# Full attention by key columns instead of by query rows, in the first two attention layers of an eight-layer kernel

## The diff under test

In the two attention phases `column_attention_phase` takes the place of `attention_phase`, and four heads (a quad) are worked on together. Row scores (a unit is one head and 128 queries) are computed only for the row's lowest value. That value, in two bf16 parts, is turned by TensorE, copied, and put by DMA as two more rows beneath the 48 of q, against rows of minus ones beneath k. Then the scores are computed again by key columns: a step is 128 keys by 512 queries for each of the four heads. Two heads share one tile of q and of k, in rows 0 to 63 and 64 to 127. ScalarE takes the exponential straight from PSUM into `pT`; a column of ones beside v gives the sums. Column scores, turned lowest values and turned outputs share a ring of three banks; row scores use four banks, the sums one. The product of a step with v is in two parts of half the queries, one before the next step's last column, one after. For L0 the bias is constant beyond a distance: it comes in by the exponential's bias operand where it is far, and by three bf16 matmuls with the identity where it is near, and GpSimd prepares it. `spread` lays the units evenly over the steps. The closing phase turns O back first and has one product instead of four stacks.

```diff
--- before.py
+++ after.py
@@ -289,21 +289,18 @@
         if buckets is not None:
             onehot, rel_bias, vec_dram = buckets
             n_buckets = rel_bias.shape[0]
-            rb, oh, vec = sb("rb", [n_buckets, heads]), sb("oh", [n_buckets, 2 * L]), sb("vec", [heads, 2 * L])
-            table_loaded, vec_done, vec_ready = sem("table_loaded"), sem("vec_done"), sem("vec_ready")
+            rb, oh, vec, above = sb("rb", [n_buckets, heads]), sb("oh", [n_buckets, 2 * L]), sb("vec", [heads, 2 * L]), sb("above", [heads, 2 * L])
+            table_loaded, vec_done, vec_ready, above_ready = sem("table_loaded"), sem("vec_done"), sem("vec_ready"), sem("above_ready")
         block = ctx.enter_context(nc.Block())
         n_loads = 3 + (3 if biases else 0)
 
         def split(eng, n):
 
             eng.wait_ge(full_ready[n], BANKS)
-            source = full[n][:].rearrange("p (t n) -> p t n", n=P)
-            if n == 0 and buckets is not None:
-                source = source[:, :, ::-1]
-            by_tile = [x[:].rearrange("p (t n) -> p t n", n=P) for x in (part[n][0], rest[n])]
-            eng.tensor_copy(by_tile[0], source).then_inc(parts_ready[n], 1)
+            source = full[n][:, ::-1] if n == 0 and buckets is not None else full[n][:]
+            eng.tensor_copy(part[n][0][:], source).then_inc(parts_ready[n], 1)
             eng.wait_ge(parts_ready[n], 1)
-            eng.tensor_tensor(by_tile[1], source, by_tile[0], ALU.subtract)
+            eng.tensor_tensor(rest[n][:], source, part[n][0][:], ALU.subtract)
             eng.drain()
             eng.tensor_copy(part[n][1][:], rest[n][:]).then_inc(parts_ready[n], 1)
             eng.wait_ge(parts_ready[n], 2)
@@ -327,8 +324,8 @@
                     sp.dma_start(dram[j], part[n][p][:]).then_inc(stored, 16)
             if buckets is not None:
 
-                sp.wait_ge(vec_ready, 4)
-                sp.dma_start(vec_dram, vec[:]).then_inc(stored, 16)
+                sp.wait_ge(above_ready, 1)
+                sp.dma_start(vec_dram, above[:]).then_inc(stored, 16)
                 n_stored += 1
             sp.wait_ge(stored, 16 * n_stored)
 
@@ -379,6 +376,9 @@
                 dve.tensor_copy(nbq[:, 1:2], bcol[:, 1:2])
             dve.drain().then_inc(nb_ready, 1)
             split(dve, 0)
+            if buckets is not None:
+                dve.wait_ge(vec_ready, 4)
+                dve.tensor_scalar(above[:], vec[:], vec[:, 2 * L - 1:2 * L], None, ALU.subtract).then_inc(above_ready, 1)
 
         @block.gpsimd
         def _(pool):
@@ -1398,6 +1398,461 @@
                 body(n)
 
 
+Q4 = 4
+FAR = 6 * P
+NP_NEAR = 3
+NEAR = 2 * P
+HALF = 64
+COLUMN_ORDER, UNIT_ORDER = (0, 2, 1, 3), (1, 0, 3, 2)
+
+
+def column_attention_phase(nc, S, name, heads, causal, operands, v_sb, O, w_out, bias_rows=None):
+
+    D = E // heads
+    AUG, K_ROWS = NP3 * D, NP3 * D + 2
+    QUADS, HALVES = heads // Q4, L // BANK
+    PER = BANK // P
+    N_HALF, NU = QUADS * HALVES, PER * Q4
+    BIASES, PT, LOWS, RING = 2, 3, 4, 3
+    steps = [(H, kt) for H in range(N_HALF) for kt in range(PER * (H % HALVES + 1) if causal else NT)]
+    units = [(H, PER * (H % HALVES) + qt, hh) for H in range(N_HALF) for qt in range(PER) for hh in UNIT_ORDER]
+    first_step = [min(n for n, s in enumerate(steps) if s[0] == H) for H in range(N_HALF)]
+    last_step = [max(n for n, s in enumerate(steps) if s[0] == H) for H in range(N_HALF)]
+
+    def first_col(n):
+
+        H, kt = steps[n]
+        return max(0, P * kt - BANK * (H % HALVES)) if causal else 0
+
+    def far_cols(n):
+
+        H, kt = steps[n]
+        return min(BANK, max(0, FAR - P * kt - BANK * (H % HALVES))) if bias_rows is not None else 0
+
+    def near_cols(n):
+
+        H, kt = steps[n]
+        return (far_cols(n), min(BANK, max(0, FAR + NEAR - P * kt - BANK * (H % HALVES)))) if bias_rows is not None else (0, 0)
+
+    def n_keys(qt):
+        return P * (qt + 1) if causal else L
+
+    def spread():
...
+    ahead, unit_end = spread()
+    TAIL = 4
+    rows_at = {n: [] for n in range(-1, len(steps) + TAIL)}
+    out_at = {n: [] for n in range(-1, len(steps) + TAIL)}
+    for H in range(N_HALF):
+        rows_at[-1 if NU * (H + 1) <= ahead else 1 + next(n for n in range(len(steps)) if unit_end[n] >= NU * (H + 1))].append(H)
+    for H in range(N_HALF):
+        out_at[next(n for n in range(min(last_step[H] + 3, len(steps) + 1), len(steps) + TAIL) if not rows_at[n] and not out_at[n])].append(H)
+
+
+    ring = [("rows", H) for H in rows_at[-1]]
+    for n in range(len(steps) + TAIL):
+        if n < len(steps):
+            ring += [("column", (n, hh)) for hh in COLUMN_ORDER]
+        ring += [("rows", H) for H in rows_at[n]] + [("out", H) for H in out_at[n]]
+    place = {x: k for k, x in enumerate(ring)}
+    columns_before = {x: sum(y[0] == "column" for y in ring[:k]) for k, x in enumerate(ring)}
+
+    with ExitStack() as ctx:
+        sb, sem, ps = phase_tools(nc, ctx, name)
...
+        def tile_of(g, hh):
+            return 2 * g + hh // 2
+
+        def half_of(hh, n):
+            return slice(HALF * (hh % 2), HALF * (hh % 2) + n)
+
+        def column_use(n, hh):
+            return n * Q4 + COLUMN_ORDER.index(hh)
+
+        def ring_bank(what, x):
+            return 4 + place[what, x] % RING
+
+        @block.sync
+        def _(sp):
+            def load_bias(g):
...
+        @block.gpsimd
+        def _(pool):
+            for b in range(2, heads // 2):
+                pool.memset(kT[b][:], -1.0).then_inc(other_minus_ones, 1)
+            pool.memset(v[:], 1.0)
+            pool.drain()
+            pool.tensor_copy(v[:, :, :, 0:D], v_sb[:].rearrange("p t (h d) -> p t h d", d=D)).then_inc(v_ready, 1)
+            if bias_rows is not None:
+                pool.wait_ge(zoned, 1)
+                for g in range(QUADS):
+                    for hh in UNIT_ORDER:
+                        h, b = Q4 * g + hh, g % BIASES * Q4 + hh
+                        pool.wait_ge(near_ready[b], 16 * (g // BIASES + 1))
+                        pool.tensor_copy(bias[b][:, 0:FAR - 1], bias[b][:, FAR - 1:FAR].broadcast_to([P, FAR - 1])).then_inc(filled, 1)
+                    for hh in range(Q4):
+                        h, b = Q4 * g + hh, g % BIASES * Q4 + hh
+                        x, to = bias[b][:, FAR:FAR + NEAR], near_parts[h]
+                        pool.tensor_scalar(far[:, h:h + 1], bias[b][:, FAR - 1:FAR], -1.0, None, ALU.mult).then_inc(far_ready, 1)
+                        pool.tensor_copy(to[:, 0, :], x).then_inc(parted, 1)
+                        pool.drain()
+                        pool.tensor_tensor(near_rest[:], x, to[:, 0, :], ALU.subtract)
+                        pool.drain()
+                        pool.tensor_copy(to[:, 1, :], near_rest[:]).then_inc(parted, 1)
+                        pool.drain()
+                        pool.tensor_tensor(to[:, 2, :], near_rest[:], to[:, 1, :], ALU.subtract).then_inc(parted, 1)
+                        pool.drain()
+
+        @block.tensor
+        def _(pe):
+            def ring_free(what, x):
+
+                if place[what, x] < RING:
+                    return
+                was, y = ring[place[what, x] - RING]
+                if was == "column":
+                    pe.wait_ge(p_ready, column_use(*y) + 1)
+                if was == "rows":
+                    pe.wait_ge(row_copied, y + 1)
+                if was == "out":
+                    pe.wait_ge(turned_copied, y + 1)
+
+            def unit(u):
+
+                H, qt, hh = units[u]
+                g, rows_of = H // HALVES, half_of(hh, AUG)
+                b, m = tile_of(g, hh), n_keys(qt)
+                pe.wait_ge(qk_ready[b], 64)
+                if u >= 2:
+                    pe.wait_ge(lows, u - 1)
+                for j in range(0, m, BANK):
+                    mm = pe.matmul(ps[:, 2 * (u % 2) + j // BANK, 0:min(BANK, m - j)], qT[b][rows_of, qt * P:(qt + 1) * P], kT[b][rows_of, j:min(j + BANK, m)], start=True, stop=True)
+                    if j + BANK < m:
+                        yield
+                mm.then_inc(scored, 1)
+                yield
+
+            def column(n, hh):
+
+                H, kt = steps[n]
+                g, hf = divmod(H, HALVES)
+                b, a, rows_of = tile_of(g, hh), first_col(n), half_of(hh, K_ROWS)
+                if n == first_step[H]:
+                    pe.wait_ge(rows_in, 16 * Q4 * (H + 1))
+                ring_free("column", (n, hh))
+                out, diagonal = ps[:, ring_bank("column", (n, hh)), :], causal and kt // PER == hf
+                nb, ne = near_cols(n)
+                mm = pe.matmul(out[:, a:BANK], kT[b][rows_of, kt * P:(kt + 1) * P], qT[b][rows_of, hf * BANK + a:(hf + 1) * BANK], start=True,
+                               stop=not diagonal and ne == nb)
+                if ne > nb:
+                    at, h = nb + BANK * hf - (FAR - P * kt), Q4 * g + hh
```

(219 more changed lines are left out.)

88 lines of the change are left out of this document (added).

## The program it belongs to

```python
# L0, per sequence: x [1024, 128]
q, k, v = proj(wq, bq), proj(wk, bk), proj(wv, bv)            # [16 heads, 1024, 8]
scores = jnp.einsum('bhqd,bhkd->bhqk', q, k) / np.sqrt(HEAD_DIM)
attn = jax.nn.softmax(scores + bias[None], axis=-1)           # bias[h, query, key] from 32 buckets of key - query
out = jnp.einsum('bhqk,bhkd->bhqd', attn, v)
return jnp.einsum('blc,dc->bld', out.transpose(0, 2, 1, 3).reshape(Bx, Lx, C), wo) + bo
# L1: the same without biases, with scores = where(tril, scores, -inf)
# between and after: x = _layernorm(x + layer(x)) with a windowed transformer, a spectral mixing,
# a routed attention, a mixture, a window attention and another windowed transformer
```

## Baseline

| | us |
|---|---|
| median of 3 runs (range) | 3242.14 (3237.42 to 3243.74) |
| span of the profiled execution, slowest core | 3237.9 |
| spans of the other cores | 3222.7 to 3232.9 |
| first attention phase, about 51 to 345 us of the span | 294 |
| second attention phase, about 776 to 986 us of the span | 210 |
| busy over the whole span: PE, DVE, ACT, POOL | 2608.9, 2130.9, 1951.3, 828.3 |

### Its profile

How to read it: one execution, slowest core, us unless ns; L and a number is a source line. 1 busy time by engine, 2 the same in 40 slices (tenths; PEclk the granted TensorE clock), 3 DMA queues, 4 the chain that set the end, 5 groups by cost and what they waited for, 6 DMA issues and landing times. The chain is left out here.

```text
span 3237.9 us, 53443 instructions; the slowest of 8 cores (3222.7 to 3237.9 us)
## 1 busy us (share of the span) xinstructions
PE 2608.9 (81%) x17024; PEld 1827.9 (56%) x17024; DVE 2130.9 (66%) x6060; ACT 1951.3 (60%) x4650; POOL 828.3 (26%) x797
## 2 busy tenths in 40 slices
PE   6999587874995234699999999979448989989896
PEld 3555366662554122366666666656336777777775
DVE  4999477665993999267777777622335666666664
ACT  4999376753881232267777777623216777777773
POOL 1000245421000488100000000000035555555550
PEclk7999799996996666589999999989658999999997
DMA  3222100001000122211011101010020000000000
GB/s 99 68 67 63 64 1 1 1 1 52 17 20 18 39 78 78 54 28 28 16 28 28 29 14 35 1 53 1 17 78 2 27 28 13 23 15 27 8 1 4
DMA packets 77087, 99.27 MB, mean 31 GB/s; under 512 B 11181, under 2 KB 60890, under 8 KB 75610
## 3 DMA queue, kind: packets, MB, share of 16 engines
q1 hardware_dynamic: 76554, 95.33, 10.2%
q0 software_dynamic: 256, 0.52, 0.1%
HBM read 70.73 MB, written 25.10 MB: 30 GB/s over the span
## 5 line engine op out<-in xcount | busy, mean ns | idle before, releaser
L578 PE MATMUL l2a_att_ps<-l2a_att_kT,l2a_att_qT 68*128 68x512 f32 (+3 forms) x1536 | 579.3, 517 | 18.2 <-DMA l2a_att_kT<-l2a_k_node 18.2
L578 PEld LDWEIGHTS l2a_att_ps<-l2a_att_kT,l2a_att_qT 68*128 68x128 f32 x1536 | 275.1, 199 | 232.5 <-issue 202.0
L652 ACT ACTIVATE l2a_att_other<-l2a_att_ps 128x512 f32<-128x512 f32 (+3 forms) x384 | 184.7, 490 | 243.6 <-PE l2a_att_ps L578 243.6
L713 DVE TENSOR_TENSOR l2a_att_s<-l2a_att_ps,l2a_att_other 128x512 f32<-128x512 f32 (+3 forms) x384 | 208.5, 555 | 155.4 <-ACT l2a_att_other L652 151.9
L718 DVE CUSTOM_DVE_ANT_0 l2a_att_s<-l2a_att_s,mask 128x128 f32<-128x128 f32 (+7 forms) x256 | 194.2, 759 | 34.8 <-issue 1.4
L1285 DVE CUSTOM_DVE_ANT_0 l3f_layers_s<-l3f_layers_ps,l3f_layers_mask 128x160 f32<-128x160 f32 x384 | 108.8, 321 | 145.8 <-PE l3f_layers_ps L1127 139.5
L641 ACT ACTIVATE l2a_att_s<-l2a_att_s,l2a_att_least 128x128 f32<-128x128 f32 (+7 forms) x256 | 197.8, 773 | 0.0
L548 POOL COPY l2a_att_weight<-l2a_weight 128x16 f32<-128x16 f32 x16 | 10.6, 665 | 691.6 <-PE l2a_att_ps L609 691.5
L1247 ACT ACTIVATE l3f_layers_s<-l3f_layers_s,l3f_layers_low 128x160 f32<-128x160 f32 x384 | 160.3, 418 | 16.0 <-DVE l3f_layers_low L1285 14.5
L1076 PE MATMUL l3f_layers_ps<-l3f_layers_wqkv,l3f_layers_hT 128*128 128x512 f32 x288 | 157.2, 687 | 14.8 <-DMA l3f_layers_wqkv<-in_L_ffn_Wqkv 14.1
L1148 PE MATMUL l3f_layers_ps<-l3f_layers_v,l3f_layers_pT 128*128 128x64 f32 x768 | 142.5, 268 | 31.6 <-ACT l3f_layers_pT L1261 30.3
(11 more groups left out here) (531 smaller groups left out, 6819.2 us busy)
## 6 DMA issues: line engine op xcount, KB each, us to landing
l0a_att_bias<-l0a_vec SPq DMA_DIRECT2D x16, 960.0 KB
l3f_layers_wqkv<-in_L_ffn_Wqkv SPq DMA_DIRECT2D x6, 1536.0 KB, 6.6
l2a_q<-l2a_route_q_stage SPq DMA_DIRECT2D x8, 1024.0 KB, 5.3
l2a_k<-l2a_route_k_stage SPq DMA_DIRECT2D x8, 1024.0 KB, 5.3
l2a_att_qT<-l2a_q SPq DMA_DIRECT2D x16, 512.0 KB
l2a_att_kT<-l2a_k SPq DMA_DIRECT2D x16, 512.0 KB
l2f_w<-in_L_ffn_W SPq DMA_DIRECT2D x2, 2048.0 KB
l3f_layers_wo<-in_L_ffn_Wo SPq DMA_DIRECT2D x6, 512.0 KB, 4.3
```

The source lines that it names most:

```text
L578: mm = pe.matmul(banks[:, c, 0:w], qT[b][0:K, at:at + P], kT[b][0:K, c * L + k0:c * L + k0 + w], start=True, stop=True)
L652: act.activation(other[:, use % 2, 0:w], unit_banks(use)[:, 1, 0:w], ACT.Copy).then_inc(other_ready, 1)
L713: dve.tensor_tensor(x[:, k0:k0 + w], banks[:, 0, 0:w], other[:, use % 2, 0:w], ALU.min).then_inc(unit_read, 1)
```

## Expected

All three engines were taken as full before, TensorE as the limit after, at 235 us for the first stage. 3242 less 54 (first attention) and 70 (second) is 3118 us; stated as 3115, range 3055 to 3185.

## On the chip

The kernel now needs 7.4% more time.

The changed kernel is slower: median 3521.2 us (3480.61 to 3682.7, 4 runs) against 3240.05 us (3237.42 to 3243.74, 4 runs); the ratio is 1.0737, 95% interval 1.0662 to 1.0812, about 239 us. The median lies above what this ratio gives because the ratio leaves disturbed runs out.

A forecast was written before the change was run, and what follows sets the result against it.

The forecast's parts named there:

- All three engines get less work: First attention: VectorE falls from 278 us to about 170, ScalarE from 282 to 180, TensorE from 283 to 197 before changes.
- the changes between kinds of matmul: TensorE, first attention: some 0.3 us for a job before, more changes now; stage taken as 235 us against a 197 sum.
- TensorE's price of a matmul: Attention phases: a further matmul of 512 columns costs some 0.21 us; 54 us for the first phase's 256 row-score matmuls.
- The slower outcome that was named: Attentions: waits leave TensorE at the lower clock or four heads' matmuls don't overlap; about 3330 us, slower has chance 0.08.
- Overlap of two heads in row halves: Attention matmuls: four heads not overlapping was named as one way to end slower, about 3330 us.
- The start of a phase: First attention: about 5 us more at its start, where GpSimd fills the far bias before the first minimum.
- The pace of a step: First attention: 3.7 us for each of 64 steps, 235 for the stage, with TensorE as the limit.
- the 54 and 70 to be saved: First attention saves 54 us; the second, causal one saves 70, taking 140 us instead of 210.

## Review

### Why the prediction was wrong

**The main cause.** The forecast was 3115 us, 125 less than before; the kernel took 281 us more by the medians (239 by the ratio). The score matmuls went from 128 rows of the array, 80 of them zeros, to 48 and 50, while the transposes over 128 rows fell away. TensorE's granted clock then fell from 0.98 and 0.97 to between 0.58 and 0.69 in the two attention phases, mostly 1.2 GHz. With the same kernel and the scores over all 128 rows, the clock in the two working stretches (from the first score matmul by key columns to the last product) was 0.94 and 0.92, and they took 299 and 179 us instead of 422 and 250. These 194 us are the most of the 237 that the two phases had lost. The kernel as a whole went to 3348 us only, 1.028 of the kernel before (1.0258 to 1.0302), because filling the added rows, and the loads that wait for it, put the start of the two stretches off by 24 and 18 us.

**All three engines get less work: right for two.** In the first phase VectorE went from 278 busy us to 172 (170 were forecast; its row minimum kept its 155 at 1223 ns each), and ScalarE from 282 to 174 (180 forecast). Both ended up idle for more than half of both phases. TensorE was to do its work in 197 us, 235 with the changes between kinds of matmul. It was busy for 403 at the low clock, and still for 258 with full rows and the loads in turn (19 before the first score matmul by key columns, and 239 after it at a clock of 0.99).

**TensorE's price of a matmul: the step that failed.** The prediction took 0.21 us for a further matmul of 512 columns from a timeline at the full clock and assumed that clock for a different mix of matmuls. In the new stream one followed the other after 0.43 us, and a step's half product showed 1.04 us instead of the 0.62 us that it showed with full rows.

**The slower outcome that was named.** It said that waits between short matmuls would leave the engine at the lower clock, or that the matmuls of the four heads wouldn't overlap, about 3330 us, and had a chance of 0.08. The lower clock came, the reason was another, and the kernel took longer than that too (3481 and 3495 us in its fastest runs). The matmuls of two heads did overlap. The engine was busy for 48.3 of 50 us at a clock of 0.50, and held 0.97 in the transformer while busy for 40.2 of 50. With the order and the waits between the engines left alone and only the rows filled, the clock came back. The Trainium skill, on the page "TensorE: Matmul & The Clock Gate", section "What's actually happening", sets the clock by how busy the engine has been recently. Busy time as the profile counts it doesn't bear this out here: the busier stretch had the lower clock. What the clock followed in these runs was how many rows of the array the score matmuls ran over, where they made up most of TensorE's work.

**Overlap of two heads in row halves: it works, and costs more than it gives.** Two score matmuls of different halves took 0.62 us together. The page "TensorEngine Tiling (Array Packing)" of the Trainium skill, section "Key Properties", says that different tiles can execute in parallel, and the trace agrees. But the run that gave the overlap up for full rows was 123 and 71 us shorter in its two stretches. Nor are the halves as such at fault: with whole tiles and 66 rows the causal stretch ran at 0.65 and took 228 us, against 182 at 0.89 with 128 rows.

**The start of a phase: mis-sized.** About 5 us were allowed. Before, the first exponential came 14 us after the phase's start; now the first score matmul by key columns comes 51 us after it (43 in the second phase, where the first exponential had come after 23). That is some 57 us in the two phases (37 and 20). In the first phase the first row minimum runs at 57.5 us, having waited 8.3 us for the bias that GpSimd spreads. The minima of twenty units (one head and 128 queries each, 1.2 us on VectorE) end at 85. Turning the lowest values, copying them and putting them back by DMA takes until 89.9. The loads of all heads' operands had been issued by 84. When three quarters of them were moved behind the first put-back, in the run with full rows, 55 and 48 us still passed; the filling of the added rows is in that, and no experiment separated the parts.

**The changes of quads (groups of four heads): not foreseen.** VectorE waited 42.3 us for the bias after the first score matmul by key columns. With full rows TensorE waited 26.9 us for VectorE and 31.3 for lowest values to be put back. When the operands were loaded in turn and the bias earlier, these waits were 0.8 and 12.1 us, and the first working stretch went from 299 to 269 us.

**The pace of a step: mis-sized.** 3.7 us were forecast for a step of the first phase; at a clock of 0.99 with the loads in turn it was 4.2 (269 us for 64 steps). TensorE's own work makes 3.7 of it (239 us), with the row scores at the start, 19 us, not counted. It was idle for the other 30 us, partly, it seems, in turns with ScalarE over the ring's three banks.

**What was left with the clock restored.** From the barrier to the closing phase the forecast means 254 and 159 us for the two phases (308 and 229 less the 54 and 70 to be saved). The change took 477 and 297, full rows 378 and 243, and full rows with the loads in turn 328 and 233. So of the 361 us by which the two phases missed, 148 remained with nearly all of the clock (0.99 and 0.89) back. In the first phase they are mostly the start (55 us where 18 or 19 were forecast) and the pace (269 where 235 were). The kernel came to 1.0056 of the kernel before (1.0004 to 1.0109), not to the 0.96 of the forecast.

### What to carry to other kernels

Before matmul time is taken from a trace at the full clock, look at how many rows of the array the matmuls of the new stream run over, not only at how busy it is: here packing heads into row halves saved array time on paper, and TensorE ran mostly at half its clock. Running the score matmuls over 128 rows, with zeros in k's added rows, brought the clock back. A single matmul of 512 columns takes the same time either way: in the kernel before its median was 389 ns over 128 rows and 386 over 48. What full rows cost is the overlap of two heads, and the filling of the added rows. And a pass that must be complete before the main work can begin should be priced at its full length, for each phase.

### What the hardware showed that was not expected

- A stream in which matmuls of 48 and 50 rows prevail held the lower clock while TensorE was 97% busy (48.3 of 50 us at 0.50). In the causal stretch the clock was 0.58 with 48 and 50 rows, 0.65 with 66 and 0.89 to 0.92 with 128.
- Rows that hold zeros in k's tile counted: with them the clock returned to 0.94. The q tile held another head's values there; rows of zeros in both operands were not tried in this stream.
- Narrow scores beside much other work did little: in the kernel before, with 48 instead of 128 rows, the ratio was 0.9997 (0.9937 to 1.0056). The clock of the first phase was 0.97 to 0.99 on six cores and 0.92 and 0.91 on two, where it had been 0.98 to 0.99 on all (one profile each).
- The output columns didn't matter here: with 32 instead of 9 in each of the product's four column groups the clock was 0.58 and 0.53.
